# Sums and value products of the softmax blocks regrouped in a one-core layer kernel, with smaller moves at its start and end

### What is the reference?

```python
xn = _layernorm(x, axis=-1)
x = x + attention(xn, ...) + ffn(xn, ...)
# attention, per batch and head group
scores = jnp.einsum('bqkgd,bskd->bkgqs', Qg, K) / scale
scores = jnp.where(causal, -jnp.inf, scores)
attn = jax.nn.softmax(scores, axis=-1)
out = jnp.einsum('bkgqs,bskd->bqkgd', attn, V).reshape(Bx, Tx, C)
return out @ Wo + bo
# feed-forward
logits = x @ gate_w                      # softmax, top 2 of 8
g = silu(einsum('td,edh->teh', x, w_gate)) * einsum('td,edh->teh', x, w_up)
routed = einsum('teh,ehd,te->td', g, w_down, comb)
shared = silu(x @ sw_gate) * (x @ sw_up) @ sw_down
```

### What does the change do?

The sums: GpSimd now adds, in a block of number 0, 1, 2, 3, the steps up to 1, 4, 7, 10 (one less in the first block of the last unit), diagonal ones among them, on their live columns alone; before it added up to none, 2, 6, 10. The first step of every block now lies in `prob_sum` directly. TensorE multiplies what is left over, and `main_time` counts those columns in place of a flat 3.5 us.

The value products: `visits` makes those of the four diagonal steps in two visits of two steps each, where `layout` had one visit per step.

The rest: in the last unit the load of the slot table and the first gathers move two blocks later; the first input batch comes in four transfers with a semaphore each, the store of the first normalised batch and the load of the second come later, a part of the shared down weights earlier; an expert's four weight transfers wait for one another from the third expert on; and the combination splits its inputs three tiles ahead in a ring of 4, where it was one tile ahead in a ring of 2.

```diff
@@ -217,7 +218,8 @@
 
-                load_x(0)
+                for t in range(TB):
+                    sp.dma_start(xs[:, t, :], xt[t]).then_inc(x_first[t], 16)
 
...
@@ -263,8 +265,6 @@
 
-                store_xn(0)
-                load_x(1)
                 for i in range(BATCHES):
...
@@ -275,14 +275,19 @@
                                      ).then_inc(q_stored[g % 2], 16)
+                        if i == 0 and g == 1:
+                            load_down(0, 4)
                     sp.wait_ge(kv_act, 3 * i + 1)
...
                     if i == 0:
-                        load_down()
+                        load_down(4, SC)
                     load_xr(TB * i)
                     load_xr(TB * i + 1)
+                    if i == 0:
+                        store_xn(0)
+                        load_x(1)
                     if i + 1 < BATCHES:
...
@@ -466,8 +471,10 @@
                 def statistics(i, t):
-                    if t == 0:
-                        dve.wait_ge(x_loaded, 16 * (i + 1))
+                    if i == 0:
+                        dve.wait_ge(x_first[t], 16)
+                    elif t == 0:
+                        dve.wait_ge(x_loaded, 16 * i)
                     dve.bn_stats(stats[:, t, :], xs[:, t, :]).then_inc(ln_step, 1)
...
@@ -919,14 +926,22 @@
 
             SLOT, OWNER, taken = {}, {}, 0
             for g in range(NG):
-                if full(g) and head_of_block(g):
+                if head_of_block(g):
                     continue
                 SLOT[g], OWNER[taken] = taken % RING, g
                 taken += 1
             TAKEN_AT = {g: n for n, g in OWNER.items()}
+            LAST_UNIT = len(BLOCKS) - NQB
+            ADDED_UP_TO = (1, 4, 7, 10)
+
+            def by_gpsimd(g):
+
+                _, qb, kt = place(g)
+                return 0 < kt <= ADDED_UP_TO[qb] - (block_of(g) == LAST_UNIT)
+
             ADDED_BY, adds = {}, 0
             for g in range(NG):
-                if full(g) and full(g + 1) and not head_of_block(g):
+                if by_gpsimd(g):
                     adds += 1
                     ADDED_BY[g] = adds
 
...
@@ -968,11 +983,19 @@
 
+            def summed_apart(b):
+
+                return [g for g in range(block_start(b) + 1, block_start(b + 1)) if g not in ADDED_BY]
+
+            def summed_columns(b):
+
+                return QB + sum(QB - q_first(g) for g in summed_apart(b))
+
             def main_time(g):
...
                 t = HG * cols / 2400 + 4 * cols / 2400 + 0.3
-                return t + (3.5 if end_of_block(g) else 0.0)
+                return t + (summed_columns(block_of(g)) * 4 / 2400 if end_of_block(g) else 0.0)
 
...
@@ -1026,21 +1049,29 @@
 
 
 
+            def visits(g):
+
+                _, qb, kt = place(g)
+                return kt < 4 * qb or kt % 2 == 1
+
             def layout(g):
 
                 mine = BESIDE[g]
                 cut = [len(mine) * j // 3 for j in range(4)]
                 gap = [[("piece", a) for a in mine[cut[j]:cut[j + 1]]] for j in range(3)]
                 next_ = [("scores", h_) for h_ in range(HG)] if g + 1 < NG else [("none", 0)] * HG
-                out_ = gap[0] + next_[0:1] + gap[1] + next_[1:2] + gap[2] + next_[2:3] + [("weigh", g)]
-                if g > 1 and end_of_block(g - 1):
-                    out_.append(("sums", block_of(g - 1)))
+                out_ = gap[0] + next_[0:1] + gap[1] + next_[1:2] + gap[2] + next_[2:3]
+                if visits(g):
+                    if g > 0 and not visits(g - 1):
+                        out_.append(("weigh", g - 1))
+                    out_.append(("weigh", g))
+                    before = [d for d in (g - 1, g - 2) if d > 0 and end_of_block(d)
+                              and all(not visits(x) for x in range(d + 1, g))]
+                    out_ += [("sums", block_of(d)) for d in before]
                 if g + 1 == NG:
                     out_.append(("sums", block_of(g)))
                 out_ += next_[3:4]
                 return [x for x in out_ if x[0] != "none"]
-
-
 
             TURN, turn = {}, 0
             FINS_BEFORE = {}
...
@@ -1147,7 +1176,8 @@
                         pool.wait_ge(added, ADDED_BY[g] - 1)
-                    pool.tensor_tensor(prob_sum[:, b % 2], prob_sum[:, b % 2], probs_of(g), ALU.add
+                    total, q0 = prob_sum[:, b % 2], q_first(g)
+                    pool.tensor_tensor(total[:, :, q0:QB], total[:, :, q0:QB], probs_of(g)[:, :, q0:QB], ALU.add
                                        ).then_inc(added, 1)
...
@@ -1169,11 +1199,11 @@
                                                 choice[:, c, t, :], None).then_inc(scattered, 16)
-                    if g == block_start(LAST_UNIT) + 2:
+                    if g == block_start(LAST_UNIT + 2):
                         pool.wait_ge(scattered, 16 * len(scatters))
...
                                        slot_d.rearrange("(p t) o -> p (t o)", p=P)).then_inc(slots_loaded, 16)
-                    if g == block_start(LAST_UNIT) + 6:
+                    if g == block_start(LAST_UNIT + 2) + 4:
                         pool.wait_ge(slots_loaded, 16)
...
@@ -1363,19 +1393,26 @@
                         pe.wait_ge(ones_set, 1)
                     wait(pe, x_read, n - 1)
                     bank = p_prep[:, n % 2]
-                    last = block_start(b + 1)
-                    more = full(block_start(b))
-                    for g in range(last - 5 if more else last - 4, last):
+                    apart = summed_apart(b)
+                    total_first = q_first(apart[0]) > 0
+
+                    def total():
+                        pe.wait_ge(added, adds_of(b))
+                        for h_ in range(HG):
+                            ins = pe.matmul(bank[h_ * DH:(h_ + 1) * DH, 0:QB], ones[:], prob_sum[:, b % 2, h_, :],
+                                            start=total_first, stop=not total_first)
+                        return ins
+
+                    if total_first:
+                        total()
+                    for g in apart:
                         q0 = q_first(g)
                         for h_ in range(HG):
                             ins = pe.matmul(bank[h_ * DH:(h_ + 1) * DH, q0:QB], ones[:],
-                                            probs_of(g)[:, h_, q0:QB], start=(g == last - (5 if more else 4)),
-                                            stop=(g == last - 1 and not more))
-                    if more:
-                        pe.wait_ge(added, adds_of(b))
-                        for h_ in range(HG):
-                            ins = pe.matmul(bank[h_ * DH:(h_ + 1) * DH, 0:QB], ones[:], prob_sum[:, b % 2, h_, :],
-                                            start=False, stop=True)
+                                            probs_of(g)[:, h_, q0:QB], start=(g == apart[0] and not total_first),
+                                            stop=(g == apart[-1] and total_first))
+                    if not total_first:
+                        ins = total()
                     ins.then_inc(x_made, 1)
 
                 pe.wait_ge(k_early_ones, 1)
...
@@ -1455,15 +1492,14 @@
                 landed = w_loaded[e % 2]
-                if e > 1:
-                    sp.wait_ge(landed, 16 * W_DMAS * (e // 2) + e % 2)
-                sp.dma_start(w_gu[:, e, :, 0, :], w_gate[e].rearrange("(k p) n -> p k n", p=P)
-                             ).then_inc(landed, 16)
-                sp.dma_start(w_gu[:, e, :, 1, :], w_up[e].rearrange("(k p) n -> p k n", p=P)
-                             ).then_inc(landed, 16)
-                sp.dma_start(w_dn[:, e, 0:HC - 1, :], w_down[e, 0:(HC - 1) * P, :].rearrange(
-                    "(k p) n -> p k n", p=P)).then_inc(landed, 16)
-                sp.dma_start(w_dn[0:H_REST, e, HC - 1, :], w_down[e, (HC - 1) * P:H, :]).then_inc(landed, 16)
+                pieces = [(w_gu[:, e, :, 0, :], w_gate[e].rearrange("(k p) n -> p k n", p=P)),
+                          (w_gu[:, e, :, 1, :], w_up[e].rearrange("(k p) n -> p k n", p=P)),
+                          (w_dn[:, e, 0:HC - 1, :], w_down[e, 0:(HC - 1) * P, :].rearrange("(k p) n -> p k n", p=P)),
+                          (w_dn[0:H_REST, e, HC - 1, :], w_down[e, (HC - 1) * P:H, :])]
+                for n, (dst, src) in enumerate(pieces):
+                    if e > 1:
+                        sp.wait_ge(landed, 16 * (W_DMAS * (e // 2) + n) + e % 2)
+                    sp.dma_start(dst, src).then_inc(landed, 16)
 
...
@@ -1682,10 +1718,10 @@
                 act.wait_ge(at_loaded[t % IN_RING], 16 * (t // IN_RING + 1))
-                wait(act, a_done, t - 1)
+                wait(act, a_done, t - IN_RING + 1)
                 if t == 0:
                     act.wait_ge(dn_lo, HC * SLOT_TILES)
-                act.activation(at_h[:, t % 2], at[:, t % IN_RING], ACT.Copy).then_inc(at_hi, 1)
+                act.activation(at_h[:, t % IN_RING], at[:, t % IN_RING], ACT.Copy).then_inc(at_hi, 1)
 
...
```

(27 more changed lines are left out.)

### What does the profiler show before the change?

How to read it: one execution, slowest core, us unless ns; L and a number is a source line. 1 busy time by engine, 2 the same in 40 slices (tenths; PEclk the granted TensorE clock), 3 DMA queues, 4 the chain that set the end, 5 groups by cost and what they waited for, 6 DMA issues and landing times.

```text
span 2282.8 us, 37426 instructions
## 1 busy us (share of the span) xinstructions
PE 2173.5 (95%) x12572; PEld 1533.2 (67%) x12572; DVE 1470.8 (64%) x2788; ACT 1243.6 (54%) x2341; POOL 1112.3 (49%) x491
## 2 busy tenths in 40 slices
PE   5999999998899999999999999999888999999989
PEld 4877777776555555555555555555457999999967
DVE  4333333236777666667666766766348999999954
ACT  3222222221356565556646565566567999999932
POOL 2222121112157487585848768478833555545510
PEclk9999999998799999999999999999999999999999
DMA  7223332342401102111030101001048444444478
GB/s 221 100 92 102 102 106 79 115 125 56 98 20 38 39 20 52 29 29 38 21 70 20 39 20 38 11 6 46 19 146 230 79 77 79 77 79 78 78 200 261
DMA packets 117630, 178.91 MB, mean 78 GB/s; under 512 B 22880, under 2 KB 47456, under 8 KB 117120
## 3 DMA queue, kind: packets, MB, share of 16 engines
q1 hardware_dynamic: 94448, 130.61, 20.1%
q0 software_dynamic: 18448, 38.24, 9.5%
q10 hardware_dynamic: 4608, 8.39, 1.0%
HBM read 104.95 MB, written 71.70 MB: 77 GB/s over the span
## 4 chain that ended last, share of the span: by engine, by line
PE 62%; DVE 6%; POOL 3%; DMA 3%; SPq 1%; issue 1%; ACT 0%; ACTq 0%; POOLq 0%; DVEq 0%
PE p_sc L1340 12%; PE p_o L1355 11%; PE p_prep L1317 10%; PE p_yr L1650 6%; PE p_gr L1637 5%; PE p_ur L1637 5%; PE p_a L1719 4%; PE p_prep L1371 4%; POOL prob_sum L1150 2%; DVE chunk_max L1231 2%; DVE masked_scores L1234 2%; DMA weights<-in_L_ffn_w_down 2%; PE p_sc L1343 1%; PE p_xr L1484 1%; DVE masked_scores L1241 1%
## 5 line engine op out<-in xcount | busy, mean ns | idle before, releaser
L1150 POOL TENSOR_TENSOR prob_sum<-prob_sum,probs 128x2048 f32<-128x2048 f32 x144 | 660.6, 4587 | 322.5 <-ACT probs L1198 311.0
L1198 ACT ACTIVATE probs<-p_sc 128x512 f32<-128x512 f32 (+3 forms) x1184 | 566.1, 531 | 449.4 <-PE p_sc L1340 249.5
L1231 DVE TENSOR_REDUCE chunk_max<-p_prep 128x1 f32<-128x1024 f32 x256 | 304.4, 1216 | 86.5 <-PE p_prep L1317 86.3
L1234 DVE CUSTOM_DVE_ANT_0 masked_scores<-p_prep,masked_tail 128x640 f32<-128x640 f32 (+3 forms) x256 | 253.2, 1019 | 95.0 <-PE p_prep L1317 94.9
L1355 PE MATMUL p_o<-probs,v_all 128*32 128x512 f32 (+3 forms) x2368 | 276.3, 539 | 0.4 <-ACT probs L1198 0.4
L1500 POOL DMA_INDIRECT y_scratch<-ye,slot_token_and_weight x71 | 138.2, 1947 | 237.9 <-ACT ye L1574 237.9
L1584 DVE TENSOR_TENSOR gu_lr<-weights,gu_hr 128x704 fp32r<-128x704 f32 x284 | 240.5, 888 | 12.5 <-ACT gu_hr L1529 8.2
L1340 PE MATMUL p_sc<-q_rest,k_early 98*128 98x512 f32 (+3 forms) x608 | 224.2, 402 | 2.9 <-DMA q_rest<-max_T 2.9
L1340 PE MATMUL p_sc<-q_rest,k_other 98*128 98x512 f32 (+3 forms) x608 | 221.3, 405 | 2.1 <-ACT probs L1198 1.4
L1529 ACT ACTIVATE gu_hr<-weights 128x704 fp32r x284 | 208.2, 784 | 12.1 <-issue 4.6
L1317 PE MATMUL p_prep<-k_early,q_rest 96*128 96x512 f32 (+2 forms) x608 | 190.5, 398 | 23.2 <-DVE chunk_max L1231 12.0
(11 more groups left out here) (214 smaller groups left out, 4321.2 us busy)
## 6 DMA issues: line engine op xcount, KB each, us to landing
q_rest<-q_columns_scratch SPq DMA_DIRECT2D x84, 256.0 KB, 4.6
xs<-in_L_attn_x SPq DMA_DIRECT2D x8, 1024.0 KB, 8.0
xn_scratch<-xn SPq DMA_DIRECT2D x8, 1024.0 KB, 5.5
q_columns_scratch<-qT_h SPq DMA_DIRECT2D x32, 256.0 KB, 2.0
q_columns_scratch<-qT_l SPq DMA_DIRECT2D x32, 256.0 KB, 2.0
xr<-in_L_attn_x SPq DMA_DIRECT2D x32, 256.0 KB, 2.9
y_scratch<-y_sb SPq DMA_DIRECT2D x32, 256.0 KB, 2.0
attention_scratch<-o_sb SPq DMA_DIRECT2D x32, 256.0 KB, 5.0
```

The source lines that it names most:

```text
L1150: pool.tensor_tensor(prob_sum[:, b % 2], prob_sum[:, b % 2], probs_of(g), ALU.add).then_inc(added, 1)
L1198: act.activation(probs_of(g)[:, h_, q0:QB], p_sc[:, n % SC_BANKS, q0:QB], ACT.Exp, scale=SCALE).then_inc(exp_done, 1)
L1231: dve.tensor_reduce(chunk_max[:, b % 2, at:at + 1], bank, AX.X, ALU.max).then_inc(x_read, 1)
L1234: dve.tensor_tensor_reduce(out=masked_scores[:, n % 2, 0:cols], in0=bank[:, 0:cols], in1=mask[:, 2 * QB - cols:2 * QB], scale=1.0, scalar= ...
```

### How long did it take before?

| What | Value |
|---|---|
| Time, median of 3 executions | 2287.49 us (2284.86 to 2289.85) |
| Profiled execution: its own time, its span | 2284.61 us, 2282.8 us |
| Mean granted TensorE clock | 0.984 |
| Busy over the span: TensorE, VectorE, ScalarE, GpSimd | 2173.5, 1470.8, 1243.6, 1112.3 us |
| Stretch 600 to 1180 us (attention): TensorE, VectorE, ScalarE, GpSimd busy | 553.82, 402.74, 328.27, 397.33 us of 580 |
| Stretch 1195 to 1700 us (attention): the same | 479.02, 309.23, 297.84, 365.00 us of 505 |
| Stretch 2171 to 2196 us (experts' end, start of the combination): TensorE busy | 16.39 us of 25 |
| Stretch 2196 to 2283 us (combination): TensorE busy | 83.48 us of 87 |

### Did it help?

The edit saved 1.4% of the run time.

The changed kernel takes 2257.14 us (median of 4 executions, 2249.62 to 2262.61) against 2287.78 us before (median of 4): a ratio of 0.986, 95% interval 0.9842 to 0.9878, or 30.6 us less. Its profiled execution took 2262.61 us, with a span of 2260.9 us and a mean granted clock of 0.973.

The account below looks back on a forecast made before the run. The prediction took TensorE to bound attention, busy 553.82 of 580 us. Its terms, 25 + 9 + 5 + 4 - 3 = 40 us saved, gave 2248 us, range 2230 to 2268 us, with chance 0.91 for faster.

Parts of the forecast that it names:

- The sums: At attention block ends, TensorE multiplies 1920 fewer left-over columns a unit: 3.2 us a unit, 25 us over eight units.
- GpSimd keeps up: In attention, GpSimd absorbs 31 more adds, about 130 us; otherwise about 2315 us, with chance 0.04 for slower.
- The two visits: In attention's diagonal steps, two fewer value-product visits in 32 blocks save 13 us, 9 counted because of waits for VectorE's maxima.
- The combination: In the combination, two more tiles at 2.78 us each fit in the wait ahead of the first sum: 5 us saved.
- The start and the slot load: New load order at the kernel's start, and slot load moved out of the last unit's longest block: 4 us saved together.
- VectorE's waits: In attention, the same maxima must come in less time, so waits for VectorE take 3 us back.

### Why was the prediction right and where it failed?

The kernel became 30.6 us faster, 2287.78 to 2257.14 us, where 40 us and 2248 us were forecast. The main cause is the shorter sums: with the sums alone changed the kernel took 2260.95 us, 28.4 us less than the 2289.36 us before on the same chip. The total came near only because errors of the other terms cancelled, which was luck.

- **The sums, 25 us forecast: right.** GpSimd took over more of the adding of probabilities, so that TensorE multiplies fewer columns at the end of a block. Changed alone, with the later load of the slot table, this brought 28.4 us (interval 19 to 35 us); TensorE's work up to the experts fell by 27.5 us in the trace. Counting columns at the 1.68 ns measured in the trace, in a stage where TensorE is busy for 95% of the time, was enough. No clock was counted, and the trace of the sums alone gave 11.9 us more to it than the trace before, while waits fell by 6.5 us.
- **GpSimd keeps up: right.** Its adds grew from 660.6 to 793.8 us, and TensorE waited 2.8 us in all for a running sum, 5.7 us before.
- **The two visits, 9 us forecast: the step failed.** The value products of a block's four diagonal steps were made in two visits instead of four, to save the cost of a visit. That price was right: with this change alone TensorE's work fell by 12.0 us, 13 forecast. But the kernel took 3.3 us more (2290.87 us, ratio 1.0014, interval 1.0004 to 1.0024). The prediction set 4 us aside for waits on VectorE's maxima and nothing for the clock. The mean granted clock fell from 0.982 to 0.975 (medians of seventeen and twelve executions), about 16 us by estimate; between the two profiled executions, of 2284.61 us before and 2295.78 us with the two visits, it was 23.9 us. Where two steps end a block without a value product between, TensorE has only narrow scores and pieces, waits for VectorE, and its granted clock falls to half: in 6 us around one such fall TensorE was busy for 4.97 us, VectorE for 5.24, and the granted clock was 0.72. The Trainium skill's page "TensorE: Matmul & The Clock Gate", section "A second HAM failure mode: psum-queue depth-cycling", describes a kernel in which frequent short waits between groups of matmuls make the clock swing between its two levels. The trace is in line with it, since the longest wait ahead of that fall was 0.64 us, but no run parts the waits from the narrow scores. With score products doubled in those steps the clock took 11.9 us of attention instead of 29.0 in the profiled executions. That is support and no proof: two traces of the same attention code differed by 11 us (29.0 and 18.1), the trace of the sums alone lost 19.3 us there without the two visits, and over all executions about half of the doubled products' cost came back. What exactly lowers the clock stays open.
- **The combination, 5 us forecast: the step failed, in sign.** The inputs of the output tiles are split three tiles ahead, where it was one. That more tiles fit in the wait ahead of the first addition held in the main: 40 products stood there instead of 24, 12 to a tile. But the prediction took the pace after it, 2.78 us a tile, as TensorE's and so as fixed. The split of tile t+3 now stands ahead of tile t's addition on VectorE, and the load for it still stood behind the addition of tile t-2 on the queue of SyncE. So a load of about 4.1 us, a split and an addition became a loop of 6.5 us for two tiles, and the combination took 12.0 us more. With the load issued ahead of that wait the kernel took 2235.89 us, 21 us under the changed one, and from the first addition to the last it took 79.0 us, 5.9 less than before: the 5 us forecast, once the load is out of the loop.
- **The start and the slot load, 4 us forecast: mis-sized.** The start alone brought 11.5 us (2277.82 against 2289.36 us). TensorE's only long wait of that stage after the first norm, 8.0 us at 57 us, was for ScalarE, which stood in its program order waiting for the down weights, and the clock was low around it (0.82 from 40 to 60 us, 0.92 from 60 to 80). With these weights asked for earlier and other transfers later, both were gone. The prediction had not looked at that wait. The slot load was measured only together with the sums.
- **VectorE's waits, 3 us to be given back: wrong in sign.** TensorE's waits for VectorE's maxima fell from 44.6 to 33.6 us over the span; the sums alone took them to 40.7 us and the visits alone to 39.2. A TensorE at half clock comes later to such a wait, which may be part of it; that was not taken apart.

The parts measured alone add up to 28.4 + 11.5 - 3.3 = 36.6 us, less the 12.0 us of the combination by the trace, 24.6 us; 30.6 were measured, and the interval of the sums alone spans some 16 us.

### What carries over to other kernels?

Before the inputs of a loop are split further ahead, follow one tile round the loop through every queue that it passes: a deeper ring can give nothing, and cost a transfer's whole latency as it did here, while the load that fills it still stands behind an output in program order. Taking work out of an engine that sets the pace only pays if what is left keeps it fed: price a regrouping with the granted clock of the stretches it thins out, as it can take back more than the work saved. And look for the one long wait of each stage before going by averages; 8 us at the start of this kernel cost 11.5.

### What did the hardware show that was not expected?

The same order of work fell into half clock in one unit (four heads of attention) and not in the one before. Timeline of TensorE in the changed kernel at the same place of two units:

```profile
727.95 0.68 PE L1347 MATMUL p_prep<-k_early,q_rest 96*128 96x384 f32 x2 [0.64 <-DVE chunk_max L1261]
...
728.85 0.86 PE L1385 MATMUL p_o<-probs,v_all 128*32 128x256 f32 x16
```

```profile
858.46 0.67 PE L1347 MATMUL p_prep<-k_other,q_rest 96*128 96x384 f32 x2 [0.64 <-DVE chunk_max L1261]
...
859.48 1.51 PE L1385 MATMUL p_o<-probs,v_all 128*32 128x256 f32 x16
```

The wait ahead of both is 0.64 us, and the 300 matmuls and more before each are the same in kind and order, yet the same 16 products take 0.86 us in one and 1.51 us in the other, and in the second the windows show the low level for the 12 us that follow (columns: length, busy time of TensorE, its weight loads, VectorE, ScalarE, GpSimd, then the granted clock, DMA share, GB/s):

```profile
860.00:866.00 6.00, 6.00 (x33) 4.90 (x26) 2.80 (x4) 3.09 (x7) 5.70 (x3) 0.50 0.73 175
866.00:872.00 6.00, 6.00 (x29) 3.07 (x32) 2.45 (x2) 1.28 (x4) 2.97 (x3) 0.50 0.01 0
```

TensorE was busy through these 12 us and the clock stayed at half all the same. What decides between the two is open. It goes with the spread of the executions: the four of the changed kernel lie 13 us apart (2249.62 to 2262.61), and the mean clock is 0.978 in the execution of 2249.62 us and 0.973 in that of 2262.61. Two traces with the same attention code, the changed kernel's and that with the loads of the combination issued earlier, lost 29.0 and 18.1 us to the clock in attention.
